# Selective-scan stage: input terms of one group of states made by ScalarE and TensorE, and a new order of steps

## The edit

Group 0 (`VIA_PE`) no longer gets its input terms from GpSimd. delta·u is reloaded, TensorE transposes it (`t_fill`), ScalarE multiplies it by the columns of B with position as partition (24 activations of 128x128 a chunk, `t_terms`), and TensorE transposes the terms back into PSUM (`transposed`, 6 transposes a step), in one buffer, from which the scan reads them. The first block is made a chunk ahead. Group 0 takes its decay from SBUF. The steps of groups 0 and 1 alternate; those of groups 2 and 3 follow. GpSimd has six input-term instructions a chunk in place of eight, and four products with C in place of two; VectorE has four in place of six. C is spread over the partitions from float32 rows in place of the bfloat16 parts, whose making falls away. `delta·u` for GpSimd (`du4`) has one buffer in place of two, filled in halves.

```diff
+ORDER = [(VIA_PE, 0), (BESIDE, 0), (VIA_PE, 1), (BESIDE, 1), (VIA_PE, 2), (BESIDE, 2), (VIA_PE, 3), (BESIDE, 3),
+         (THIRD, 0), (THIRD, 1), (THIRD, 2), (THIRD, 3), (FOURTH, 0), (FOURTH, 1), (FOURTH, 2), (FOURTH, 3)]
+PAIRS = [(BESIDE, 0), (BESIDE, 2), (THIRD, 0), (THIRD, 2), (FOURTH, 0), (FOURTH, 2)]
+ROWS = [(VIA_PE, 0), (VIA_PE, 1), (BESIDE, 0), (BESIDE, 1)]
+POOL_TIMES = [(THIRD, 0), (THIRD, 2), (FOURTH, 0), (FOURTH, 2)]
-LEAD_SCAN = 8
+LEAD_SCAN = 12
-        du4 = [sb(f"du4_{j}", [P, DB, LC]) for j in range(2)]
+        du4 = sb("du4", [P, DB, LC])
+        terms = psum_da[0][:, P:P + LC]
...
+            def copy_du4(i, kc, e):
+                j, c = parity(kc)
+                wait_for(sp, in_dram(s_spill_u[c], i, kc), (s_dbu, count(i, kc, NP, e - 1 + CREDIT)))
...
+            def transposed(i, kc, b):
+                pe.wait_ge(s_scan, count(i, kc, DS, 2 * b - 1 + CREDIT))
+                for tb in range(TB):
+                    if b == 0:
+                        pe.wait_ge(s_tm, count(i, kc, TB, tb + 1 + CREDIT))
+                    ins = pe.transpose(terms[:, tb * P:(tb + 1) * P], dbu_t[:, tb, b, :, :].rearrange("t s q -> t (s q)"), ident[:])
+                ins.then_inc(s_tr, 1)
+            def c_row(i, kc, f):
...
+                pe.matmul(psum_c[:, 0:HB], pick[e * NBC:(e + 1) * NBC, f // 2 * P:(f // 2 + 1) * P],
+                          crow[e * NBC:(e + 1) * NBC, a * HB:(a + 1) * HB], start=True, stop=True, tile_position=(e * NBC, 0)
+                          ).then_inc(s_c, 1)
...
+                if on(q0):
+                    if r == 0:
+                        c_row(i, kc, 0)
+                    if r in (1, 3, 5):
+                        transposed(i, kc, (r + 1) // 2)
+                if not early:
+                    if r == 0:
+                        y_add(i, kc - 1, THIRD, 0)
+                    if r == 2:
+                        y_add(i, kc - 1, THIRD, 1)
+                    if r == 5:
+                        y_add(i, kc - 1, FOURTH, 0)
+                        y_add(i, kc - 1, FOURTH, 1)
...
+            def t_terms(i, kc, tb):
...
+                for s in range(SG):
+                    ins = act.activation(dbu_t[:, tb, :, s, :], du_t[:, tb * P:(tb + 1) * P].rearrange("t (b q) -> t b q", q=32),
+                                         ACT.Identity, scale=b_col[:, j, c * TB + tb, s:s + 1])
+                ins.then_inc(s_tm, 1)
...
+            def body(i, last):
+                for kc in range(CHUNKS):
+                    input_terms(i, kc, 3)
+                    input_terms(i, kc, 4)
+                    input_terms(i, kc, 5)
+                    more = not (last and kc + 1 >= CHUNKS)
+                    times_c(i, kc, 0)
+                    if more:
+                        input_terms(i, kc + 1, 0)
+                    times_c(i, kc, 1)
+                    if not (last and kc + 2 >= CHUNKS):
+                        product(i, kc + 2)
+                    if more:
+                        input_terms(i, kc + 1, 1)
+                    times_c(i, kc, 2)
+                    times_c(i, kc, 3)
+                    if more:
+                        input_terms(i, kc + 1, 2)
...
+                if g == VIA_PE:
+                    dve.wait_ge(s_tr, count(i, kc, DB, b + 1 + CREDIT))
+                    dve.tensor_tensor_scan(hk[:, 1:LC + 1], da[b % 2][:], terms, hk[:, LC:LC + 1] if c else 0.0, ALU.mult, ALU.add
+                                           ).then_inc(s_scan, 1)
+                    return
...
+                if r in (8, 10, 12, 14) and on(q):
+                    times_c(i, kc, (r - 8) // 2)
                 if on(q):
                     scan(i, q)
-                if r in (1, 3) and not early:
-                    times_c(i, q0 - DS, 3, r // 2)
-                if r == 5 and not early:
-                    gate(i, q0 - DS)
-                if r > 8 and r % 2 and on(q):
-                    times_c(i, q0, (r - 5) // 4, r // 2 % 2)
+                if r == 7 and not early:
+                    gate(i, kc - 1)
```

More of the change, by code:

```diff
@@ L203, in _, with load @@
                 sp.dma_start(dst, src).then_inc(s_w, 16)
-            def load(n, j, c):
+            def load(n, c):
                 t, e = c * LC, min((c + 1) * LC, L - 1)
[L208 to L229, removed]
+                sp.dma_start(xs[0:DM, 3 + t:3 + t + LC], d["xn"][bass.ds(n * DM, DM), t:t + LC]).then_inc(s_xs[c], 16)
@@ L243, in load_parts @@
[L243 to L268, removed]
@@ L270, in b_load, with in_dram, bc_in_dram, copy_delta4 @@
-            def b_load(i, k):
-                j, c, g, _ = where(k)
-                wait_for(sp, bc_in_dram(i, k), (s_dbu, i * (BODY // 2) + ((k - DS + RUN) // 2 + CREDIT)))
+            def in_dram(done, i, kc, n=16):
+                return done, i * (SEQS * n) + (kc // CH + 1) * n
+            def bc_in_dram(i, kc):
+                e = kc % CH // 2
+                return in_dram(s_spill_bc[e], i, kc, 16 * BC_PIECES[e])
+            def copy_delta4(i, kc):
+                j, c = parity(kc)
+                wait_for(sp, in_dram(s_spill_d[c], i, kc), (s_da, count(i, kc, DS, CREDIT - DS)))
+                for b in range(SG):
+                    sp.dma_start(delta4[kc % 2][32 * b:32 * b + 32, :, :],
+                                 d["spill"][0, j, :, c * LC:(c + 1) * LC].rearrange("(b q) t -> q b t", q=32)
+                                 ).then_inc(s_delta4[kc % 2], 16)
@@ new lines, in copy_du4, with reload_du @@
+            def copy_du4(i, kc, e):
+                j, c = parity(kc)
+                wait_for(sp, in_dram(s_spill_u[c], i, kc), (s_dbu, count(i, kc, NP, e - 1 + CREDIT)))
+                for b in range(SG):
+                    sp.dma_start(du4[32 * b:32 * b + 32, 2 * e:2 * e + 2, :],
+                                 d["spill"][1, j, 2 * e * 32:(2 * e + 2) * 32, c * LC:(c + 1) * LC].rearrange("(b q) t -> q b t", q=32)
+                                 ).then_inc(s_du4[e], 16)
+            def reload_du(i, kc):
+                j, c = parity(kc)
+                wait_for(sp, in_dram(s_spill_u[c], i, kc), (s_tm, count(i, kc, TB, CREDIT)))
+                sp.dma_start(du_t[:], d["spill"][1, j, :, c * LC:(c + 1) * LC]).then_inc(s_dut, 16)
@@ L274, in b_load @@
+            def b_load(i, kc, g):
+                j, c = parity(kc)
+                used = max(p for p, (gp, _) in enumerate(PAIRS) if gp == g) + 1
+                wait_for(sp, bc_in_dram(i, kc), (s_dbu, count(i, kc, NP, used - NP + CREDIT)))
                 for b in range(SG):
@@ L288, in _ @@
[L288 to L292, removed]
-            for e in range(2):
-                spill_bc(0, 0, e, True)
-                spill_parts(0, e, True)
-                load_parts(0, e, True)
-                spill(0, 0, e + 1, True)
-            copy4(0, 0)
-            for g in range(DB):
-                b_load(0, g * RUN)
-            c_load(0, 0)
+                    sp.dma_start(cb[g][32 * b:32 * b + 32, :],
+                                 d["bc_spill"][j, DS + g * SG + b:DS + g * SG + b + 1, c * LC:(c + 1) * LC].broadcast_to([32, LC])
+                                 ).then_inc(s_cb[g], 16)
@@ new lines, in load_rows @@
+            def load_rows(i, kc):
+                j, c = parity(kc)
+                e = kc % 2
+                wait_for(sp, bc_in_dram(i, kc), (s_c, count(i, kc, 4, CREDIT - 4)))
+                sp.dma_start(crow[e * NBC:(e + 1) * NBC, :], d["bc_spill"][j, :, c * LC:(c + 1) * LC]).then_inc(s_crow[e], 16)
+            sp.wait_ge(s_pad, 2)
+            for c in range(CH):
+                load(0, c)
+            for kc in range(2):
+                skip_rows(0, kc)
+            spill_d(0, 0, 0)
@@ new lines, in _ @@
+            spill_bc(0, 0, 0)
+            spill_u(0, 0)
+            reload_du(0, 0)
+            copy_delta4(0, 0)
+            for e in range(2):
+                copy_du4(0, 0, e)
+            for g in bb:
+                b_load(0, 0, g)
+            for g in cb:
+                c_load(0, 0, g)
+            load_rows(0, 0)
+            spill_d(0, 0, 1)
+            spill_bc(0, 0, 1)
+            spill_d(0, 0, 2)
+            sp.wait_ge(s_z, UPS + CREDIT)
+            for c in range(CH):
+                load(1, c)
@@ new lines, in step @@
+                if not on(q - r + DS):
+                    return
+                if r == 0:
+                    spill_u(i, kc)
+                if r == 1:
+                    copy_delta4(i, kc)
+                if r == 3:
+                    reload_du(i, kc)
+                if r == 4:
+                    b_load(i, kc, BESIDE)
+                if r == 7:
+                    b_load(i, kc, THIRD)
+                if r == 9:
+                    copy_du4(i, kc, 0)
+                if r == 12:
+                    copy_du4(i, kc, 1)
+                    b_load(i, kc, FOURTH)
@@ L351, in _ @@
         def _(pe):
-            for s in (s_c, s_y, s_of, s_fill):
```

(138 more changed lines are left out.)

390 lines of the change are left out of this document (197 added, 193 removed).

## The program it belongs to

```python
xconv = silu(conv_b + sum(conv_w[:, k] * xpad[:, k:k + L, :] for k in range(4)))
delta = softplus(dt_raw @ dt_proj_w.T + dt_proj_b)
A = -exp(A_log)
def step(h, inp):
    d_t, B_t, C_t, u_t = inp
    dA = exp(d_t[:, :, None] * A)
    h = dA * h + d_t[:, :, None] * B_t[:, None, :] * u_t[:, :, None]
    y = einsum('bds,bs->bd', h, C_t)
    return (h, y)
y = (ys + xconv * D_p) * silu(z)
return einsum('bld,md->blm', y, out_proj_w)
```

## Baseline

| | before |
|---|---|
| median of 3 runs | 20534.88 us |
| the profiled execution, its time / its span | 20536.47 us / 20534.7 us |
| VectorE (DVE) busy | 17614.5 us, 86% |
| GpSimd (POOL) busy | 15969.0 us, 78% |
| TensorE (PE) busy | 15245.0 us, 74% |
| ScalarE (ACT) busy | 11476.0 us, 56% |
| mean granted TensorE clock | 0.743 of full speed |

### Its profile

The page is one execution under the profiler, slowest core; times in us unless marked ns, Lnnn a source line. Parts: engine busy times, 40 slices in busy tenths (PEclk is TensorE's granted clock), DMA queues, the critical chain, the costliest instruction groups (busy, mean ns, idle before and its releaser), DMA issues. The chain is left out here.

```text
span 20534.7 us, 236079 instructions
## 1 busy us (share of the span) xinstructions
PE 15245.0 (74%) x59692; PEld 5843.0 (28%) x59692; DVE 17614.5 (86%) x14540; ACT 11476.0 (56%) x16181; POOL 15969.0 (78%) x5612
## 2 busy tenths in 40 slices
PE   5566666676666666666666777766766799989999
PEld 3311111111111111111111111111111355556666
DVE  4399999999999999999999999999999422258888
ACT  6656666666666666666666666666666211135555
POOL 3399999999999999999999999999999433324444
PEclk8766666666666666666666666666666899999999
DMA  3377777777777777777777777777777433322323
GB/s 161 145 179 173 179 177 175 179 178 174 179 174 179 177 175 180 177 175 178 174 179 177 174 180 177 175 178 174 179 178 175 122 112 112 111 84 110 115 109 111
DMA packets 1440396, 3295.82 MB, mean 161 GB/s; under 512 B 295153, under 2 KB 518148, under 8 KB 1403908
## 3 DMA queue, kind: packets, MB, share of 16 engines
q1 hardware_dynamic: 1438980, 3279.77, 61.4%
HBM read 2555.89 MB, written 700.71 MB: 159 GB/s over the span
## 5 line engine op out<-in xcount | busy, mean ns | idle before, releaser
L662 POOL TENSOR_TENSOR dbu<-du,bb 128x1536 f32<-128x1536 f32 x3072 | 10535.6, 3442 | 1023.4 <-DVE h L766 1003.5
L766 DVE TENSOR_TENSOR_SCAN h<-psum_da,dbu 128x768 f32<-128x768 f32 (+1 forms) x6144 | 10484.5, 1743 | 194.0 <-ACT psum_da L572 166.9
L572 ACT ACTIVATE psum_da<-delta,a_neg 128x768 f32<-128x768 f32 x6144 | 5519.0, 903 | 5071.2 <-DVE h L766 5019.6
L773 DVE TENSOR_TENSOR h<-h,psum_c 128x1536 f32<-128x1536 f32 x2304 | 3982.6, 1729 | 1.0 <-PE psum_c L409 1.0
L426 PE MATMUL psum_y<-h,fold 128*32 128x384 f32 x24576 | 3648.8, 704 | 1.3 <-DVE h L773 1.1
L409 PE MATMUL psum_c<-parts,pick 96*128 96x384 bf16 x2304 | 990.4, 430 | 3379.2 <-DVE h L773 3377.6
L670 POOL TENSOR_TENSOR h<-h,cb 128x1536 f32<-128x1536 f32 x768 | 2439.1, 3176 | 0.0
L1231 PE MATMUL proj_psum<-proj_y,proj_w 128*128 128x384 f32 x6144 | 1990.8, 486 | 17.2 <-ACT proj_y L1307 17.2
L409 PEld LDWEIGHTS psum_c<-parts,pick 96*128 96x128 bf16 x2304 | 232.5, 101 | 5671.6 <-DVE h L773 5589.3
L1274 DVE SCALAR_TENSOR_TENSOR proj_xin<-proj_psum,proj_bias,proj_xin 128x768 f32<-128x768 f32 x192 | 195.4, 1018 | 1523.7 <-PE proj_psum L1231 1523.7
L417 PE MATMUL psum_y<-u,diag_d 128*128 128x384 f32 x1536 | 1099.2, 869 | 531.7 <-DVE z L781 531.7
(11 more groups left out here) (240 smaller groups left out, 20316.2 us busy)
## 6 DMA issues: line engine op xcount, KB each, us to landing
delta<-delta_spill SPq DMA_DIRECT2D x1536, 384.0 KB, 7.0
du<-delta_spill SPq DMA_DIRECT2D x1536, 384.0 KB, 12.5
bb<-bc_spill SPq DMA_DIRECT2D x6144, 96.0 KB, 2.5
delta_spill<-delta SPq DMA_DIRECT2D x384, 384.0 KB, 2.8
delta_spill<-du SPq DMA_DIRECT2D x384, 384.0 KB, 3.3
cb<-bc_spill SPq DMA_DIRECT2D x1536, 96.0 KB, 2.5
xs<-normed_input SPq DMA_DIRECT2D x640, 192.0 KB, 3.3
norm_x<-in_x SPq DMA_DIRECT2D x64, 1152.0 KB, 14.0
```

The costliest lines, as they stand in the source:

```text
L572: act.activation(psum_da[k % DA_RING][:, 1:LC + 1], delta4[k // DS % 2][:, b, :], ACT.Exp, scale=a_neg[:, g * DB + b:g * DB + b + 1]).then ...
L662: pool.tensor_tensor(dbu[k // 2 % DBU_RING][:, :, 1:LC + 1], du4[k // DS % 2][:, b:b + 2, :], spread(bb[g][:], 2, LC), ALU.mult).then_inc( ...
L766: dve.tensor_tensor_scan(hk[:, t:LC + 1], psum_da[k % DA_RING][:, t:LC + 1], dbu[k // 2 % DBU_RING][:, k % 2, t:LC + 1], 0.0, ALU.mult, AL ...
L773: dve.tensor_tensor(h[:, g * DB:(g + 1) * DB, t:t + HB], h[:, g * DB:(g + 1) * DB, t + 1:t + 1 + HB], spread(psum_c[:, 0:HB], DB, HB), ALU ...
```

## Timing with the edit

Change in run time: +17.8%.

The changed kernel takes 24172.36 us (median of 4 runs, 24151.07 to 24217.95), against 20535.86 us for the kernel before, timed beside it (median of 4 runs): 1.178 times as long, with a 95% interval of 1.176 to 1.179. It is 3636.5 us slower, or 9.5 us for each of the 384 chunks. The profiled execution has a span of 24216.2 us.

What follows compares the result with a forecast made beforehand. VectorE was taken to bound the scan stage at 39.1 us a chunk; its 3.45 us saving, less GpSimd waiting and transpose stalls, gave about 37.3 us, 690 us saved, so 19840 us, range 19260 to 20700 us.

Steps and rivals of the forecast that it cites:

- VectorE bounds the stage and would lose 3.45 us of work a chunk: Scan stage: VectorE, busy 3918 of 4000 us, loses two of six products with C, 1.73 us each; chunk could reach 35.7 us.
- TensorE's work, 38 us a chunk: Scan stage: about 32 more transposes at 0.25 us (8 us) and float32 C rows (5.7 us for 2.6) bring TensorE to 38.
- The hope that denser work raises the clock: TensorE in the scan stage: its 38 us a chunk, figured at the old clock, would be less if denser work raises it.
- GpSimd nearly fills the chunk, with 0.5 to 1 us of waiting: Scan stage: GpSimd has 35.2 us of work a chunk; its next input terms wait 0.5 to 1 us for single-buffered du4.
- ScalarE adds some 7 us a chunk and stays below the limit: Scan stage: ScalarE, at 24.0 us a chunk before, gains some 7 us and does not become the limit.
- 0.5 to 1.5 us of stalls a chunk: Single terms buffer: six transposes take about 1.5 us under a 1.7 us scan, with folds and woven projections in the queue.
- The sum, 37.3 us a chunk: Scan stage, all engines together: a chunk takes about 37.3 us, 1.8 less than before, saving 690 us for 19840 us.
- The other side, 40.5 us a chunk and 21070 us: Eight alternating steps: TensorE's queue delays three transpose groups by 1.5 to 2 us each; slower by over 0.2% given 0.15.
- 19210 us, the forecast with nothing but VectorE's saving: Whole kernel: the floor if all of VectorE's 3.45 us a chunk comes back, 1325 us over 384 chunks.

## Review

### Why the prediction was wrong

The main cause of the slowdown is what the change puts into TensorE's one in-order queue: the transposes of delta·u, the transposes of the terms, and the C rows (C spread over the partitions) in float32. With the transposes (and the waits and evacuations that go with them) left out and the C rows in bfloat16 the kernel took 21595.6 us, 2577 us of the 3637 us gained back. One by one they gave 832, 1042 and 723 us, which add up to 2597. The second cause is where the change puts the woven projections for z. With four of them moved to earlier steps and all work kept the kernel took 23467.5 us, 705 us less; moved in the kernel without the additions, 693 us less, at nearly the same granted clock (0.65 and 0.64). Both together took 20902.2 us, 366 us above the kernel before.

Point by point, with times per chunk read between 8000 and 12000 us, where the changed kernel does 82.3 chunks of 48.6 us each:

- **VectorE bounds the stage and would lose 3.45 us of work a chunk.** It bounded it before, and its work fell, from 38.3 to 35.6 us. That is 2.7 us and not 3.45: the products with C fell by 3.4 us, but the scans rose from 27.3 to 27.8 us. It no longer bounds: it was busy for 2933 of 4000 us after the change, and a chunk takes 48.6 us.
- **TensorE's work, 38 us a chunk.** It measured 35.9 us (2958 us over 82.3 chunks). The four C rows took the 5.7 us forecast; the 32 transposes took 6.0 us (494.4 us over 82.3 chunks) and not 8. Six transposes took 1.54 us where the granted clock was 0.50, at the lower of its two levels, 0.88 us where it was 1.00, and 1.05 us in the mean; the estimate was 1.5. The hope that denser work raises the clock did not come true: the granted clock is 0.68 before and after.
- **GpSimd nearly fills the chunk, with 0.5 to 1 us of waiting.** It was busy for 2868 of 4000 us, 34.8 us a chunk (35.2 were expected). It did wait for the refilled `du4`, 2.3 us a chunk (191.3 us in the stretch), but VectorE's rows hold no wait for GpSimd, so this term cost nothing that the profile shows.
- **ScalarE adds some 7 us a chunk and stays below the limit.** It did: 24.0 us a chunk became 30.9, and it was busy for 2540 of 4000 us. With three quarters of its new activations left out the kernel was 309 us faster, so its part was small, though not nothing.
- **0.5 to 1.5 us of stalls a chunk, because the scan of 1.7 us covers the 1.5 us of transposes.** This is the step that failed. VectorE waits 7.2 us a chunk for the terms alone, and 12.9 us in all (1062 us over 82.3 chunks), where it waited 0.8 us before. The cover was worked out as if the transposes could start when their buffer was released. Where the wait was longest they started 7.1 us after that, with outputs, a sum and a projection ahead of them, after TensorE had waited for `psum_w`. The prediction named the folds and the woven projections in the same queue, and worked out no time for them.
- **The sum, 37.3 us a chunk.** It compared each engine's work with the chunk. TensorE's 38 us by its own figures stood above the 37.3 us that it forecast, and the figure was waved off by the clock. TensorE's waits for other engines come on top: 48.6 less 35.9, or 12.7 us a chunk. TensorE's work is now as long as VectorE's (35.9 and 35.6 us), and each waits for the other, so that a wait of one can be handed to the other; this reading is argued from the timelines and was not tested by itself.
- **The other side, 40.5 us a chunk and 21070 us.** It named the right mechanism, transposes late in TensorE's queue, and priced only three waits of 1.5 to 2 us. It left out that C rows and step sizes come through the same queue (5.0 us a chunk together), and the six turns of `psum_w` (z, z, output, z, z, step size) placed in six successive steps. The kernel before had a step or more between any two of them.

The waits were no price list either. With the transposes of the terms left out, 7.2 us of waiting a chunk went, 2.7 us came back, and the wait for the step size grew from 2.6 to 4.4 us a chunk (388.3 us over 87.6 chunks). Nor is all of a gain the work that was taken out, as the clock moved too: with the woven projections in bfloat16 it was 0.63, with the C rows in bfloat16 0.72, with the z projections moved 0.72, against 0.68. How the three single gains split between work and clock is open.

Still open is the rest. Against 19210 us, the forecast with nothing but VectorE's saving, the kernel without additions and with the projections moved is 1692 us longer. Its largest wait is that for the step size, 349 of 4000 us, which comes by way of TensorE, ScalarE and VectorE in turn. Whether ScalarE's 24 activations, the other moved projections or the new order of GpSimd's work hold it up was not tried.

### What to carry to other kernels

When work moves to an engine that also feeds the limiting one, its idle share is no budget. TensorE was busy for only 69% of the stretch before, and most of its idle time was a wait for VectorE to free the buffer of the C rows:

```profile
L409 PE MATMUL psum_c<-parts,pick 96*128 96x384 bf16 x614 | 263.3, 429 | 884.6 <-DVE h L773 884.2
```

Yet taking some 8 us of its new work a chunk out again (35.9 to 28.0 us) gave back 2577 us, 6.7 us a chunk. Look at what stands in front of the urgent instruction in the in-order queue, and at each shared buffer whose turns that queue waits for. A wait in the profile says where a delay arrives, and only taking the work out says what it is worth, with the granted clock read beside the time.

### What the runs showed of the hardware that was not expected

A scan with both operands in SBUF ran at 2.86 to 2.99 us beside GpSimd's products, against 1.75 to 1.80 us for the same 128x768 scan with one operand in PSUM. GpSimd's instructions grew from 3.44 to 3.86 us and from 3.18 to 3.79 us in the same run. The Trainium skill, "SBUF — State Buffer", section "SBUF: two separate sides", says that a VectorE instruction with two SBUF inputs and a GpSimd instruction take the same port pair in turn, each for its whole length; this run agrees in that both sides slowed. It also shows that a stand-in for data must lie in the same memory as what it replaces.

The mean time of one instruction is not what one adds to a busy engine. The 1984 ScalarE activations of 128x128 in the stretch have a mean of 0.388 us, and together they kept the engine busy for 627.2 us, 0.32 us each: in a row they overlap.
